# Exact expert tile counts, and the mamba norms' reciprocal root moved from GpSimd to ScalarE and VectorE

## The edit

The rounding to a multiple of the ring is dropped, so that the counts are 71 and 39, and the semaphores of the gathers count for each row buffer by itself. At mamba `RootHalves` replaces `Halves`: ACT takes the square root (`root`), DVE the reciprocal and the shift (`finish`), and POOL issues the gathers in one run. `finish` of both norms stands before `scan` in the step of DVE, and `root` of both behind `silu_c1` in the step of ACT.

```diff
-SLOT_TILES_L0 = ring_multiple((TOP_K * N + E * (P - 1)) // P)
-SLOT_TILES_L1 = ring_multiple((N + E * (P - 1)) // P)
+SLOT_TILES_L0 = (TOP_K * N + E * (P - 1)) // P
+SLOT_TILES_L1 = (N + E * (P - 1)) // P
...
-        net.gathers += 16 * (tiles // R)
+        net.gathers = [gathered_before[u] + 16 * len(range(u, tiles, R)) for u in range(R)]
...
-                    sp.wait_ge(stored[u], 16 * (tiles // R))
+                    sp.wait_ge(stored[u], 16 * len(range(u, tiles, R)))
...
-        out_ln, in_ln = Halves(net, "mo", ctx), Halves(net, "mi", ctx)
+        out_ln, in_ln = RootHalves(net, "mo", "mb", ctx), RootHalves(net, "mi", "mb", ctx)
...
-                for s in range(first, B):
-                    if there(s + 4):
-                        in_ln.factor(pool, c, s + 4)
-                    share = TOP_K * TB + (2 if s > first else 0)
-                    fetch(done, done + share // 2)
-                    if there(s + 5):
-                        out_ln.factor(pool, c, s + 5)
-                    fetch(done + share // 2, done + share)
-                    done += share
+                fetch(TOP_K * TB, TOP_K * NT)
...
                 for s in range(first, B + 1):            # DVE
                     if there(s - 1):
                         add(s - 1)
+                    if there(s + 4):
+                        out_ln.finish(dve, c, s + 4)
+                    if there(s + 3):
+                        in_ln.finish(dve, c, s + 3)
                     if there(s):
                         scan(s)
...
                 for s in range(first, B):                # ACT
                     if there(s + 1):
                         silu_c1(s + 1)
+                    if there(s + 4):
+                        out_ln.root(act, c, s + 4)
+                    if there(s + 3):
+                        in_ln.root(act, c, s + 3)
                     if there(s + 4):
                         rows = mixed[:, tiles_of(s + 4), :]
                         out_ln.normalise(act, c, s + 4, rows, rows)
```

More of the change, by code:

```diff
@@ L34 @@
 FETCH_RING = 4
-def ring_multiple(tiles):
-    return -(-tiles // RING) * RING
-SLOT_TILES_L0 = ring_multiple((TOP_K * N + E * (P - 1)) // P)
-SLOT_TILES_L1 = ring_multiple((N + E * (P - 1)) // P)
+SLOT_TILES_L0 = (TOP_K * N + E * (P - 1)) // P
+SLOT_TILES_L1 = (N + E * (P - 1)) // P
 FAR_AWAY = 1.0e6
@@ L132, in __init__ @@
         self.fetched = [self.sem(f"fetched{u}", ctx) for u in range(FETCH_RING)]
-        self.gathers = self.fetches = 0
+        self.gathers, self.fetches = [0] * RING, 0
         self.xn_rows = nc.dram_tensor("xn_rows", (N, D), F32, kind="Internal").ap()
@@ L686, in turn @@
                 def turn(j):
-                    pe.wait_ge(gathered[j % R], gathered_before + 16 * (j // R + 1))
+                    pe.wait_ge(gathered[j % R], gathered_before[j % R] + 16 * (j // R + 1))
                     c["xt_ready"].wait(pe, j - 1)
@@ L810, in combine_mamba @@
         for ln in (out_ln, in_ln):
-            for n in Halves.NAMES.split():
+            for n in RootHalves.NAMES.split():
                 c[f"{ln.name}_{n}"] = Tally(net.sem(f"mb_{ln.name}_{n}", ctx))
@@ L843, in fetch @@
                             ).then_inc(fetched[b % rings], 16)
-                done = TOP_K * TB
-                fetch(0, done)
+                fetch(0, TOP_K * TB)
                 for u in range(2):
@@ L850, in _ @@
                 pool.memset(keep[:, :], KEEP).then_inc(padded, 1)
-                for ln in (out_ln, in_ln):
-                    pool.memset(ln.minus_half[:, :], -0.5).then_inc(padded, 1)
-                pool.wait_ge(padded, 6)
-                for s in range(first, B):
-                    if there(s + 4):
-                        in_ln.factor(pool, c, s + 4)
-                    share = TOP_K * TB + (2 if s > first else 0)
-                    fetch(done, done + share // 2)
-                    if there(s + 5):
-                        out_ln.factor(pool, c, s + 5)
-                    fetch(done + share // 2, done + share)
-                    done += share
+                pool.wait_ge(padded, 4)
+                fetch(TOP_K * TB, TOP_K * NT)
             @block.vector
@@ L926, in _ @@
                 last.then_inc(folded, 1)
-                dve.wait_ge(padded, 6)
+                dve.wait_ge(padded, 4)
                 for s in range(first, B + 1):
@@ L975, in _ @@
                 act.wait_ge(held.loaded, held.to_load)
-                act.wait_ge(padded, 6)
+                act.wait_ge(padded, 4)
                 for s in range(first, B):
@@ L1039, in _ @@
                 pe.wait_ge(folded, 1)
-                pe.wait_ge(padded, 6)
+                pe.wait_ge(padded, 4)
                 for s in range(first, B):
```

## The computation

```python
x = x + 0.5 * _L0_ffn_ref(_layernorm(x), ...)   # mixture m0: 2 of 8 experts, D=128, H=512
x = x + _L0_attn_ref(_layernorm(x), ...)        # mamba
x = x + 0.5 * _L0_ffn_ref(_layernorm(x), ...)   # mixture m1
x = x + 0.5 * _L1_ffn_ref(_layernorm(x), ...)   # mixture m2: 1 of 8 experts, capacity 768
x = x + _L1_attn_ref(_layernorm(x), ...)        # power attention
x = x + 0.5 * _L1_ffn_ref(_layernorm(x), ...)   # mixture m3

def _L0_ffn_ref(x, ...):
    combine = (one_hot(topk_idx) * topk_w[..., None]).sum(axis=1)
    out = 0.5 * gelu(flat @ shared_W + shared_b)
    for e in range(n_exp):
        out = out + combine[:, e:e + 1] * (gelu(flat @ W1[e] + b1[e]) @ W2[e] + b2[e])
    mean, var = out.mean(-1), ((out - mean) ** 2).mean(-1)
    return (out - mean) * rsqrt(var + 1e-5) * gamma + beta       # the outer norm

def _L0_attn_ref(x, w_in, conv_w, conv_b, w_B, w_C, w_out):
    xp, z = split(x @ w_in, 2)
    xc = silu(causal_conv4(xp, conv_w) + conv_b)
    def step(h, xt):
        h = h * 0.9 + 0.1 * (xt @ w_B)
        return (h, h @ w_C)
    _, ys = lax.scan(step, zeros, xc)
    return (ys * silu(z)) @ w_out
```

## Where the time went without the edit

| quantity | value |
|---|---|
| median of three runs | 1878.15 us (1877.9 to 1879.09) |
| profiled execution, time and span | 1883.32 us, 1881.6 us |
| busy: PE / DVE / ACT / POOL | 1484.5 / 1265.1 / 1059.5 / 681.2 us |
| 64 gathers at mamba, first and last start | 223.2 and 325.3 us |
| DVE scans at mamba (x8), first and last start | 300.1 and 391.8 us |
| granted PE clock, 222 to 236, 236 to 300, 300 to 345, 345 to 420 us | 0.53, 0.62, 0.85, 0.84 |

### Profiler output for the unedited kernel

The page is one execution under the profiler, slowest core; times in us unless marked ns, Lnnn a source line. Parts: engine busy times, 40 slices in busy tenths (PEclk is TensorE's granted clock), DMA queues, the critical chain, the costliest instruction groups (busy, mean ns, idle before and its releaser), DMA issues. The chain is left out here.

```text
span 1881.6 us, 29947 instructions
## 1 busy us (share of the span) xinstructions
PE 1484.5 (79%) x9624; PEld 1076.8 (57%) x9624; DVE 1265.1 (67%) x2666; ACT 1059.5 (56%) x2657; POOL 681.2 (36%) x688
## 2 busy tenths in 40 slices
PE   3699628964998135956899999999999999985790
PEld 3599613443998125944455555555555555545790
DVE  5665357656654575544688888888888888875551
ACT  4366424443666243643676666776666776654460
POOL 0387378101882753542122222222222222220526
PEclk8699857976999556965899999999999999995895
DMA  6122411010222223310000000000000000001223
GB/s 202 36 69 73 142 47 39 1 37 23 73 73 54 62 65 96 72 46 13 1 1 1 1 1 1 1 1 1 1 1 1 1 1 1 1 1 46 57 58 89
DMA packets 75496, 70.01 MB, mean 37 GB/s; under 512 B 12320, under 2 KB 67632, under 8 KB 75088
## 3 DMA queue, kind: packets, MB, share of 16 engines
q1 hardware_dynamic: 62032, 40.82, 7.1%
q0 software_dynamic: 13312, 27.29, 6.4%
HBM read 42.89 MB, written 25.17 MB: 36 GB/s over the span
## 5 line engine op out<-in xcount | busy, mean ns | idle before, releaser
L627 POOL DMA_INDIRECT m_xg<-xn_rows,m_row_of x224 | 254.4, 1136 | 376.2 <-POOLq L462 274.4
L671 ACT ACTIVATE m_hid<-m_h_ps,m_wb 128x128 f32<-128x128 f32 x896 | 256.5, 369 | 132.8 <-PE m_h_ps L697 132.2
L645 DVE COPY m_wb<-l_experts 128x1156 f32 x224 | 187.9, 841 | 166.4 <-DVE m_ys L657 154.7
L697 PE MATMUL m_h_ps<-m_xg_t,m_wb 128*128 128x128 f32 x1792 | 243.6, 280 | 1.9 <-ACT m_xg_t L665 1.0
L1560 POOL TENSOR_TENSOR pa_y_rstd<-pa_sq_sum,pa_head_eps 128x8 f32<-128x8 f32 x64 | 12.8, 200 | 628.9 <-DVE pa_sq_sum L1524 628.9
L705 PE MATMUL m_y_ps<-m_wb,m_hid 128*128 128x128 f32 x1792 | 237.8, 276 | 1.4 <-ACT m_hid L671 1.4
L1581 ACT ACTIVATE pa_a<-pa_a 128x1024 f32<-128x1024 f32 (+1 forms) x192 | 175.6, 915 | 102.6 <-DVE pa_a L1484 100.3
L1484 DVE SCALAR_TENSOR_TENSOR pa_a<-pa_s_ps,pa_decay 128x1024 f32<-128x1024 f32 (+1 forms) x192 | 197.1, 1040 | 44.0 <-PE pa_o_ps L1715 25.2
L697 PEld LDWEIGHTS m_h_ps<-m_xg_t,m_wb 128*128 128x128 f32 x1792 | 224.0, 196 | 3.9 <-issue 2.7
L705 PEld LDWEIGHTS m_y_ps<-m_wb,m_hid 128*128 128x128 f32 x1792 | 218.9, 193 | 2.1 <-ACT m_hid L671 2.1
L1700 PE MATMUL pa_s_ps<-pa_q_t,pa_k_t 64*128 64x512 f32 (+3 forms) x1024 | 191.5, 472 | 0.9 <-ACT pa_k_t L1614 0.9
(11 more groups left out here) (272 smaller groups left out, 2822.7 us busy)
## 6 DMA issues: line engine op xcount, KB each, us to landing
y_slots<-m_ys SPq DMA_DIRECT2D x224, 64.0 KB, 1.5
l_experts<-in_l_experts_dram SPq DMA_DIRECT2D x2, 4624.0 KB, 15.8
xn_rows<-m_nm_xn SPq DMA_DIRECT2D x24, 256.0 KB, 2.3
m_xg<-xn_rows,m_row_of POOLq DMA_INDIRECT x224, 3.0
stream<-in_x_dram SPq DMA_DIRECT2D x8, 256.0 KB, 5.1
m_yl<-y_slots,m_slot_of POOLq DMA_INDIRECT x128, 2.5
xn_rows<-m_cm_xn SPq DMA_DIRECT2D x8, 256.0 KB, 2.2
out_dram<-stream SPq DMA_DIRECT2D x8, 256.0 KB, 2.3
```

The costliest lines, as they stand in the source:

```text
L627: pool.indirect_dma_start(xg[j % R][:, :], None, net.xn_rows, bass.IndirectOffsetOnAxis(ap=row_of[:, j:j + 1], axis=0)).then_inc(gathered[ ...
L645: c["w_ready"].by(dve.tensor_copy(wb[j % W_RING][:, :], flat(experts.weights[:, bass.ds(e, 1), :])))
L671: last = act.activation(hid[j % 2][:, k, :], h_ps[j % 2][:, k, :], ACT.Gelu, bias=wb[j % W_RING][:, B1_AT + k:B1_AT + k + 1])
L697: last = pe.matmul(h_ps[j % 2][:, k, :], wb[j % W_RING][:, k * P:(k + 1) * P], xg_t[j % 2][:, :], start=True, stop=True, skip_group_check= ...
```

## Timing with the edit

Change in run time: -1.2%.

The changed kernel took 1858.61 us (median of four runs, 1856.25 to 1861.15), the kernel before 1878.62 us in the same comparison: ratio 0.9884, 95% interval 0.9868 to 0.9900, so 20.0 us were gained. The profiled execution took 1856.25 us, its span is 1854.4 us. Against the profile of before it is 27 us shorter, more than the medians differ, since that profile was one of the longer executions and the one after the shortest of its four; places are read from the profiles, prices from the medians.

A forecast was written before the change was run, and what follows sets the result against it. The prediction took the tile loop's fixed pace to bound the expert stages and GpSimd to bound mamba before the change: 1878.15 - 7.7 (tiles) - 8 (mamba) = about 1862 us, range 1851 to 1871 us.

The forecast's parts named there:

- Tiles: Four expert stages: counts 72 to 71 and 40 to 39, twice each; four tiles fewer at 1.92 us, 7.7 us gained.
- GpSimd's list set the pace at mamba: Mamba stage: 64 gathers and both norms' factors on GpSimd set the pace; alone, gathers need 10.4 us a batch.
- Table loads: Mamba, ScalarE: changing between square root and Silu costs two loads of 1.28 us a step, about 13 more in all.
- The term that was mis-sized: Mamba norms, first to eighth: 92 us for 102.8 us, 2.6 us lost behind the last norm; about 8 us gained.
- The worst case: Mamba steps tied by VectorE-ScalarE-TensorE loop: gathers bring nothing, 13 loads cost 16.7 us against 7.7 us; 1887 us; chance of slower 0.04.

## Afterwards

### Why the prediction was right, and where its sum was off

**The cause.** The changed kernel took 1858.61 us against 1878.62 us, 20.0 us less. Two separate gains make it up: four tiles fewer in the expert loops, and at mamba the power of each norm no longer stands in GpSimd's queue behind gathers. With the mamba part alone the kernel took 1869.28 us against 1879.68 us (10.4 us, 8 to 14 us by the interval); with the exact counts alone 1873.72 us against 1880.71 us (7.0 us, 3 to 8 us). Their sum, 17.4 us, agrees with the whole within the intervals. The forecast was 1862 us, about 16 us less, from the same two parts.

**Tiles: right.** The prediction took four tiles at the loop's 1.92 us each, 7.7 us; measured were 7.0 us. The loop ran 52 tiles in 100 us in both kernels, so its pace did not change. The four tiles taken out could never hold a token and still cost 1.75 us each, because the count is fixed ahead of the run.

**GpSimd's list set the pace at mamba: right.** Before the change, every norm's power stood in GpSimd's order between gathers, and ScalarE idled 69.4 us before the outer norm until GpSimd had got there. After, it idles 2.9 us before the norm and 39.0 us before the root for VectorE's variance; leaving out the first norm, which either kernel has to wait for, 45.0 us have become about 17.5 us. The eight outer norms, 102.8 us from first to last before, lie within 89.2 us. That the list was the limit shows in the kernel before with eight gathers a step for ten: its first four intervals shrank from 62.5 us to 54.1 us. The same run shows what the prediction had not seen: the two extra gathers were needed. Without them a combine waited 8.5 us for rows, the next power 8.7 us for the combine, and the kernel took 1894.61 us, 15 us more than before.

**What the move of the norms is worth, and what GpSimd's free time is worth.** With the norms on ScalarE and VectorE but GpSimd kept about as busy, by powers on spare data that nobody waits for (its gathers take 100.1 us, 102.1 us before the change), the kernel took 1873.98 us against 1879.68 us. So 5.7 us (1.7 to 7.1 us by the interval) come with hardly any relief of GpSimd, and the rest of the 10.4 us, 4.7 us by the medians, from the gathers that no longer have powers between them; in its trace two combines wait for their rows, 1.9 and 5.1 us, which they don't do with GpSimd free. The split is rough. The 5.7 us are net of the table loads that came with the move; how much of them is the place in GpSimd's queue, and how much the power itself (1.04 us and a product on GpSimd for a root and a reciprocal of 0.2 us each), was not separated.

**Table loads: the count was right, their place was not.** ScalarE loads a table whenever it changes between the square root and Silu, 1.28 us each. The prediction counted 13 more loads; the trace has 14 where one stood. Taking the 13 out (a copy in the root's place) gave 1861.38 us, 7.9 us less than the mamba part alone. The traces show five places where a load counts: the first norm comes 1.4 us later with its load, and the four steps from the fourth norm to the eighth take 56.7 us with the loads and 51.2 us without them. In the later steps they cost nothing: from the last norm to the last sequence it is 51.9 us with them and 51.7 us without.

The rows show both kinds. VectorE's timeline after the change, a step with a combine (the add of one sequence, the reciprocal of the norm, the scan) and then two later steps (add to add):

```profile
311.62 0.68 DVE L905 TENSOR_TENSOR stream<-stream,mb_y_ps 128x512 f32<-128x512 f32 x1
314.01 0.18 DVE L259 RECIPROCAL mb_mo_tmp<-mb_mo_tmp 128x4 f32<-128x4 f32 x1 [1.71 <-ACT mb_mo_tmp L254]
...
314.59 1.21 DVE L894 TENSOR_TENSOR_SCAN mb_state<-mb_keep,mb_taken 16x512 f32<-16x512 f32 x1
...
326.08 0.68 DVE L905 TENSOR_TENSOR stream<-stream,mb_y_ps 128x512 f32<-128x512 f32 x1
...
338.39 0.69 DVE L905 TENSOR_TENSOR stream<-stream,mb_y_ps 128x512 f32<-128x512 f32 x1 [0.88 <-PE mb_y_ps L1025]
```

VectorE stands idle for 1.71 us until ScalarE has loaded its table (1.28 us) and taken the root, then scans: here the load is paid (with a copy in the root's place it stands idle for 0.28 us). The step from 326.08 to 338.39 us has two loads on ScalarE as well and lasts 12.31 us, to the hundredth what the step from 345.54 to 357.85 us lasted before, which had none. TensorE is busy all through that step, 12.40 of 12.40 us, as before, so the loads fall into time that ScalarE had to spare:

```profile
326.00:338.40 12.40, 12.40 (x44) 5.81 (x43) 8.84 (x24) 11.33 (x21) 0.00 (x0) 1.00 0.00 0
```

(a window of the profile after: stretch, length, busy time of PE, PEld, DVE, ACT and POOL, granted clock, DMA).

**The term that was mis-sized.** The prediction gave mamba 8 us: 92 us for the seven intervals between norms (11 us for each of the three early ones, 14.7 us for each of the four later ones), and 2.6 us lost again behind the last norm to two more loads. Measured were 89.2 us and no loss, since the steps behind the last norm are TensorE's. The early intervals lasted 9.5, 9.6 and 13.3 us, so their sum, 32.4 us where 33 us were forecast, came out by luck; the later ones lasted 13.3 us and three times 14.5 us.

Corrected, the term is 102.8 - 89.2 = 13.6 us by these two profiles. In the profile of the exact counts alone, whose mamba is that of before, the norms take 100.4 us, which would make it 11.2 us; the medians give 10.4 us for the part alone. One pair of profiles prices no closer than this: from the last tile of m1 to the end, which the mamba part does not touch, five profiles with equal counts took 1273 to 1280 us.

**The worst case** of the prediction, that all 13 loads land on the loop and the earlier gathers bring nothing (1887 us), was wrong in both halves: the part at mamba gains 10.4 us, and only five of the 13 loads show in the time.

### What to carry to other kernels

A short operation that others wait for is expensive in the queue of an engine that also issues transfers ahead of need: it waits for transfers nobody needs yet, and where it waits itself, the transfers behind it wait too. Before moving it, ask what the order of the list was buying: cutting the gathers that seemed too many cost 15 us here. A table load on ScalarE is priced by the step it falls into, so look for what fills that step. Where a count fixed ahead of the run is rounded up, each rounded-up tile costs a whole turn of the loop.

### What the runs showed of the hardware

A change of ScalarE's table cost little more than its load. In the changed kernel the load at 312.48 us ends at 313.76 us, and the root starts at 313.77 us. What a change costs in all shows beside the kernel with a copy in the root's place. ScalarE's timeline of the mamba part alone, from Silu to the root:

```profile
301.13 0.72 ACT L956 ACTIVATE mb_xc<-mb_conv,mb_conv_b 128x512 f32<-128x512 f32 x1 [0.32 <-DVE mb_conv L884]
301.87 1.28 ACT L254 ACT_TABLE_LOAD   x1
303.16 0.20 ACT L254 ACTIVATE mb_mo_tmp<-mb_mo_tmp 128x4 f32<-128x4 f32 x1
```

and the same place with the copy:

```profile
298.40 0.72 ACT L956 ACTIVATE mb_xc<-mb_conv,mb_conv_b 128x512 f32<-128x512 f32 x1 [0.32 <-DVE mb_conv L884]
299.03 0.19 ACT L254 ACTIVATE mb_mo_tmp<-mb_mo_tmp 128x4 f32<-128x4 f32 x1
```

From the start of Silu to the next instruction it is 2.03 us with the load and 0.63 us without, so a change costs 1.40 us here, about what each of the five places above lost. The Trainium skill (ScalarE: Activation LUTs, section "What ACT_TABLE_LOAD costs") gives the same 1283 ns for the load and adds about 1380 ns of drain to every change, 2.66 us in all. No such drain shows here.

TensorE's granted clock was lower toward the end of the mamba stage in the profile of before. The windows of before, late in the stage (stretch, length, then PE, PEld, DVE, ACT and POOL busy, clock):

```profile
376.00:382.00 6.00, 5.84 (x25) 2.83 (x24) 3.51 (x5) 3.62 (x6) 0.00 (x0) 1.00 0.00 0
382.00:388.00 6.00, 4.26 (x8) 0.97 (x8) 2.91 (x3) 0.35 (x1) 0.00 (x0) 0.88 0.00 0
388.00:394.00 6.00, 4.10 (x19) 3.23 (x19) 1.81 (x2) 0.59 (x1) 0.00 (x0) 0.78 0.00 0
394.00:402.00 8.00, 6.28 (x19) 3.88 (x18) 1.54 (x2) 0.00 (x0) 0.00 (x0) 0.50 0.00 0
```

and of after:

```profile
359.00:365.00 6.00, 4.10 (x22) 2.48 (x21) 4.87 (x6) 2.21 (x3) 0.00 (x0) 1.00 0.00 0
365.00:371.00 6.00, 5.07 (x23) 2.36 (x22) 2.12 (x3) 0.59 (x1) 0.00 (x0) 1.00 0.00 0
371.00:380.00 9.00, 5.76 (x20) 4.15 (x20) 2.83 (x3) 0.00 (x0) 0.00 (x0) 0.68 0.00 0
```

In both, with the columns as in the window above, TensorE begins to pause once the projections are done. Before, the clock was at half, 1.2 GHz, all through the last stretch; after, the stretch of 365 to 371 us still had the full 2.4 GHz. The last two sequences took 9.3 and 10.5 us before and 7.7 and 9.0 us after, 3.1 us of the 27 us between the two profiles. It goes with the kernel in all seven profiles: where the norms have moved and GpSimd only issues gathers (three kernels), the first of these two sequences took 7.7 us at a granted clock of 1.00; in the other four, the one with powers on spare data among them, 9.3 us at 0.82. It is one profile of each kernel, and why the clock falls earlier in those four is not shown.
